# Late query projection of a graph transformer: split over two steps, buffers outside the gather ring, and a chunk loop unrolled 24 times

## The diff under test

It has two parts. The loop over chunks now has 24 chunks in its body and 4 turns in place of 6 and 16. The late queries move: their weights, rows and masks go to the message buffer and the second one-hot buffer, so the gather of chunk 2 waits only for a copy of the weights; blocks 0 to 12 stay ahead of the scores of chunk 0, the VectorE work of three more is put between the products of step 0, and the rest is put into the gaps of step 1 (three operations at each of 13 places of the statistics of chunk 0), with its TensorE and ScalarE parts spread over that step. From block 16 on VectorE does the first rescaling operation as well. The query loads of chunk 1 wait for 16 blocks (before: 25), and those of chunk 2 for all 25.

```diff
@@ -52,6 +53,8 @@
 ROW = 2 * D
 NX = 1280
 QB = 0
+TURN = 24
+FIRST, BEFORE = 13, 16
 NODES_FIRST = TE * CT // NB
 
 
...
@@ -123,13 +126,13 @@
         body(*chunks)
 
     peeled = 3
-    turns = (NCH - 1 - peeled) // 6
+    turns = (NCH - 1 - peeled) // TURN
     for k in range(peeled):
         step(0, k)
     with eng.Fori(0, turns) as turn:
-        for k in range(6):
+        for k in range(TURN):
             step(turn, peeled + k)
-    for c in range(peeled + 6 * turns, NCH + 2):
+    for c in range(peeled + TURN * turns, NCH + 2):
         step(0, c)
 
 
...
-        spare = kv[2][:, :, :].rearrange("p j f -> p (j f)")
-        late_rows = [spare[:, (3 + 2 * i) * D:(5 + 2 * i) * D].rearrange("p (i f) -> p i f", i=2) for i in range(2)]
-        late_masked = [spare[:, 7 * D + i * NT * NB:7 * D + (i + 1) * NT * NB].rearrange("p (t n) -> p t n", t=NT) for i in range(4)]
+        in_msg = msg[:, :, :].rearrange("p j f -> p (j f)")
+        in_onehot = onehot[1][:, :, :].rearrange("p j f -> p (j f)")
+        late_wq = in_onehot[:, 0:NT * D].rearrange("p (t n) -> p t n", t=NT)
+        late_rows = [in_onehot[:, (NT + 2 * i) * D:(NT + 2 * i + 2) * D].rearrange("p (i f) -> p i f", i=2) for i in range(2)]
+        pieces = [in_msg[:, k * NB:(k + 1) * NB] for k in range(8)] + [in_onehot[:, (NT + 4) * D + k * NB:(NT + 4) * D + (k + 1) * NB] for k in range(4)]
+        late_masked = [pieces[i * NT:(i + 1) * NT] for i in range(4)]
...
+                    if not ch.before(3):
+                        done = late_before(NBLK if ch.before(2) else BEFORE if ch.before(1) else NODES_FIRST)
                         for i in range(2):
                             sp.wait_ge(s["late_out"][i], 16 * ((done + 1 - i) // 2))
...
                     if isinstance(ch.turn, int) and ch.c == 2:
-                        pool.wait_ge(s["late_scaled"], late_before(NBLK) * (NT - 1))
-                        for i in range(2):
-                            pool.wait_ge(s["late_out"][i], 16 * ((late_before(NBLK) + 1 - (i + QB) % 2) // 2))
+                        pool.wait_ge(s["late_wq"], l + 1)
...
+                    if q == 0 and ch.before(1) and not ch.before(2):
+                        act.wait_ge(s["late_scaled"], (l + 1) * (3 * NBLK - BEFORE))
+                        for i in range(2):
+                            act.wait_ge(s["late_out"][i], 16 * ((late_before(NBLK) + 1 - i) // 2))
...
+                        a.activation(late_wq, wq, ACT.Copy).then_inc(s["late_wq"], 1)
+                        late_scale(0)
+                        for b in range(BEFORE):
+                            if b + 1 < BEFORE:
                                 late_scale(b + 1)
                             late_out(b)
-                            if b == 12:
+                            if b == NODES_FIRST:
                                 build_spread(ch, 0, True)
                                 build_spread(ch, 1, True)
                         query_out(ch, 0, True)
                         query_out(ch, 1, True)
+                    second = ch is not None and ch.before(1) and not ch.before(2)
+                    behind = iter(range(BEFORE, NBLK) if second else ())
+
+                    def late_outs(count):
+                        for b in itertools.islice(behind, count):
+                            late_out(b)
+
...
+                    late_outs(1)
                     if ch:
                         query_out(ch, 2, False)
+                        late_outs(1)
                         build_spread(ch, 3, False)
+                    late_outs(1)
...
                     if nxt:
                         build_spread(nxt, 0, False)
+                        late_outs(1)
                         build_spread(nxt, 1, False)
+                    late_outs(1)
...
-                        for b in late:
+                        pe.wait_ge(s["late_wq"], l + 1)
+                        for b in range(BEFORE):
                             late_query(b)
...
+                    second = ch is not None and ch.before(1) and not ch.before(2)
+                    behind = iter(range(BEFORE, NBLK) if second else ())
+
+                    def late_queries(count):
+                        for b in itertools.islice(behind, count):
+                            late_query(b)
+
                     if prev:
                         to_rows(prev, 0, "max_edges")
+                    late_queries(1)
                     if ch:
                         spread_queries(ch, 2, False)
                         turn_keys(ch, 2, False)
+                    late_queries(1)
...
                         sum_heads(ch, 3)
+                    late_queries(1)
                     if nxt:
                         for q in range(2):
                             spread_queries(nxt, q, False)
...
-                    dve.wait_ge(s["late_first"], n + 1)
+                    if b < BEFORE:
+                        dve.wait_ge(s["late_first"], l * BEFORE + b + 1)
+                    else:
+                        dve.wait_ge(s["late_masked"], (n + 1) * NT)
+                        yield v.tensor_scalar(x_b, late_masked[n % 4][0], rest[:, 0:1], None, ALU.mult).then_inc(s["late_scaled"], 1)
                     for t in range(1, NT):
-                        if t > 1:
-                            dve.wait_ge(s["late_scaled"], n * (NT - 1) + t - 1)
-                        v.scalar_tensor_tensor(x_b, late_masked[n % 4][:, t, :], rest[:, t:t + 1], x_b, ALU.mult, ALU.add).then_inc(s["late_scaled"], 1)
-
-                for b in late[0:3]:
-                    late_mask(b)
-                for b in late:
-                    late_scale(b)
-                    if b + 3 < NBLK:
-                        late_mask(b + 3)
+                        if b >= BEFORE or t > 1:
+                            dve.wait_ge(s["late_scaled"], scaled_before(b + 1) - (NT - t))
+                        yield v.scalar_tensor_tensor(x_b, late_masked[n % 4][t], rest[:, t:t + 1], x_b, ALU.mult, ALU.add).then_inc(s["late_scaled"], 1)
+
+                def late_work():
+                    for b in range(3):
+                        yield from late_mask(b)
+                    for b in late:
+                        yield from late_scale(b)
+                        if b + 3 < NBLK:
+                            yield from late_mask(b + 3)
+
+                late_ops = late_work()
+
+                def late_fill():
+                    while True:
+                        for _ in range(3):
+                            next(late_ops, None)
+                        yield
...
+                    begins = ch is not None and not ch.before(1)
+                    if begins:
+                        for _ in range(3 * 3 + 5 * FIRST):
+                            next(late_ops)
+                    late_left = prev is not None and not prev.before(1)
+                    if late_left:
+                        more = late_fill()
                     parts = stats(prev, more) if prev else iter(range(6))
                     for part in range(6):
                         next(parts)
                         if ch and part < NQ:
                             product(ch, part)
-                    for _ in more:
+                            if begins and part < BEFORE - FIRST:
+                                for _ in range(5):
+                                    next(late_ops)
+                    for _ in late_ops if late_left else more:
                         pass
+                    if late_left:
+                        dve.wait_ge(s["late_mm"], late_before(NBLK))
+                        dve.wait_ge(s["late_scaled"], (l + 1) * (3 * NBLK - BEFORE))
                     if prev:
```

More of the change, by code:

```diff
@@ L17 @@
+import itertools
 from contextlib import ExitStack
@@ L91, in __init__ @@
         self.l, self.turn, self.k = l, turn, k
-        self.c = turn * 6 + k
+        self.c = turn * TURN + k
         self.par, self.tri = k % 2, k % 3
         self.all = l * NCH + self.c
-        self.use = l * -(-(NCH - self.par) // 2) + (turn * 3 + k // 2)
-        self.use3 = l * -(-(NCH - self.tri) // 3) + (turn * 2 + k // 3)
+        self.use = l * -(-(NCH - self.par) // 2) + (turn * (TURN // 2) + k // 2)
+        self.use3 = l * -(-(NCH - self.tri) // 3) + (turn * (TURN // 3) + k // 3)
     def quarters(self, q):
@@ L810, in edge_semaphores @@
            "scores", "messages",
-           "summed", "added", "stat_steps", "pe_steps", "act_steps", "carry_init", "late_masked", "late_first", "late_scaled", "late_mm", "late_sb"]
+           "summed", "added", "stat_steps", "pe_steps", "act_steps", "carry_init", "late_wq", "late_masked", "late_first", "late_scaled", "late_mm", "late_sb"]
     s = {n: sem(n) for n in one}
@@ L860, in late_before, with scaled_before @@
             return l * len(late) + (b - QB)
+        def scaled_before(b):
+            return l * (3 * NBLK - BEFORE) + (2 * b if b <= BEFORE else 3 * b - BEFORE)
         def scores_t(ch):
```

(39 more changed lines are left out.)

## The program it belongs to

```python
def hgt_layer(x, ntype, src, dst, etype, Wk, Wq, Wv, Wa, pri, Watt, Wmsg, skip):
    k, q, v = (typed_linear(x, ntype, W).reshape(n, H, HD) for W in (Wk, Wq, Wv))
    k_e, q_e, v_e = k[src], q[dst], v[src]
    # kw, mv: k_e and v_e times the matrices of the edge's type, per head
    a = jnp.sum(kw * q_e, axis=-1) * pri.T[etype] / SQRT_D
    ea = jnp.exp(a - segment_max(a, dst)[dst])
    attn = ea / segment_sum(ea, dst)[dst]
    h = segment_sum((mv * attn[:, :, None]).reshape(-1, H * HD), dst)
    h = typed_linear(h, ntype, Wa)
    alpha = sigmoid(skip)[ntype][:, None]
    return h * alpha + x * (1.0 - alpha)
# two layers, then
x = layernorm(x + layers(x))
```

## Baseline

| what | before |
|---|---|
| time, median of 3 runs | 4552.72 us (4551.34 to 4553.63) |
| time of the profiled execution | 4550.12 us |
| its span in the trace | 4548.4 us |
| PE busy | 3727.5 us (82%) |
| DVE busy | 3517.7 us (77%) |
| ACT busy | 3193.5 us (70%) |
| POOL busy | 3120.1 us (69%) |
| gathers of POOL | 3224, 3066.2 us busy, 951 ns mean |
| idle of POOL ahead of them | 1064.4 us, of it "issue" 913.9 us |

### One profiled run, no edit

How to read it: one execution, slowest core, us unless ns; L and a number is a source line. 1 busy time by engine, 2 the same in 40 slices (tenths; PEclk the granted TensorE clock), 3 DMA queues, 4 the chain that set the end, 5 groups by cost and what they waited for, 6 DMA issues and landing times. The chain is left out here.

```text
span 4548.4 us, 126198 instructions
## 1 busy us (share of the span) xinstructions
PE 3727.5 (82%) x28306; PEld 3364.9 (74%) x28306; DVE 3517.7 (77%) x12402; ACT 3193.5 (70%) x7526; POOL 3120.1 (69%) x3300
## 2 busy tenths in 40 slices
PE   8887887888877878888898888887888887888887
PEld 6777777777777777777677777777777777777777
DVE  6787777777777777877777777777777777777786
ACT  4577777777777777777436777777777777777774
POOL 0477777777777777777205777777777777777773
PEclk9999999999999999999799999999999998999998
DMA  8866666666666676666367666666666666666662
GB/s 316 270 198 197 188 201 194 192 199 194 193 197 191 199 200 196 191 196 196 110 264 220 195 196 197 191 195 199 192 193 198 193 192 195 190 198 195 190 199 65
DMA packets 742417, 895.61 MB, mean 197 GB/s; under 512 B 120562, under 2 KB 597808, under 8 KB 741553
## 3 DMA queue, kind: packets, MB, share of 16 engines
q0 software_dynamic: 154752, 422.78, 32.7%
q1 hardware_dynamic: 571409, 457.20, 32.4%
q10 hardware_dynamic: 15392, 6.66, 0.5%
HBM read 794.81 MB, written 91.36 MB: 195 GB/s over the span
## 5 line engine op out<-in xcount | busy, mean ns | idle before, releaser
L940 POOL DMA_INDIRECT kv<-kv_table,edge_ix x3224 | 3066.2, 951 | 1064.4 <-issue 913.9
L1106 PE MATMUL bank<-edge_onehot,edge_msg 128*128 128x128 f32 x6448 | 954.8, 302 | 196.8 <-DVE edge_msg L1226 192.9
L1238 DVE TENSOR_TENSOR acc<-acc,bank 128x128 f32 x3224 | 917.6, 285 | 203.8 <-PE bank L1111 71.4
L1106 PEld LDWEIGHTS bank<-edge_onehot,edge_msg 128*128 128x128 f32 x6448 | 856.6, 211 | 225.4 <-issue 116.2
L972 ACT ACTIVATE edge_dist<-ramp,edge_ix 128x128 bf16<-128x128 f32 x3232 | 1020.9, 388 | 0.0
L1063 PE MATMUL bank<-edge_spread,edge_qw 128*128 128x128 f32 x6448 | 916.4, 288 | 7.9 <-ACT edge_spread L986 6.5
L998 ACT ACTIVATE edge_qe<-bank 128x512 f32<-128x512 f32 x808 | 475.7, 589 | 607.0 <-PE bank L1063 599.7
L1089 PE MATMUL bank<-edge_prod,head_sum 128*128 128x128 f32 x6448 | 901.4, 290 | 0.3
L1063 PEld LDWEIGHTS bank<-edge_spread,edge_qw 128*128 128x128 f32 x6448 | 828.3, 201 | 26.9 <-ACT edge_spread L986 7.4
L1089 PEld LDWEIGHTS bank<-edge_prod,head_sum 128*128 128x128 f32 x6448 | 806.7, 200 | 18.0 <-DVE edge_prod L1215 0.3
L1077 PE MATMUL bank<-ident,kv 128*128 128x128 f32 x3224 | 519.2, 286 | 230.9 <-DMA kv<-kv_table,edge_ix 229.6
(11 more groups left out here) (145 smaller groups left out, 3446.2 us busy)
## 6 DMA issues: line engine op xcount, KB each, us to landing
edge_qw<-queries SPq DMA_DIRECT2D x3232, 64.0 KB
edge_pl<-places SPq DMA_DIRECT2D x202, 512.0 KB
kv_table<-kv SPq DMA_DIRECT2D x100, 768.0 KB, 4.2
kv<-kv_table,edge_ix POOLq DMA_INDIRECT x3224
edge_em<-edge_masks SPq DMA_DIRECT2D x202, 192.5 KB
queries<-kv ACTq DMA_DIRECT2D x50, 128.0 KB
edge_tm<-tile_masks SPq DMA_DIRECT2D x202, 4.0 KB
acc<-in_x SPq DMA_DIRECT2D x6, 512.0 KB, 6.3
```

What stands on the lines that cost most here:

```text
L940: pool.indirect_dma_start(kv[ch.tri][:, j, :], None, table[:, :], bass.IndirectOffsetOnAxis(ap=ix[ch.tri][:, j:j + 1], axis=0)).then_inc(s ...
L1106: last = t_.matmul(ag_ps[q % 2][:, k * TE:(k + 1) * TE], msg[:, q * QT + k, :], onehot[ch.par][:, q * QT + k, :], start=True, stop=True)
L1238: v.tensor_tensor(acc[:, bass.ds(at[j], TE)], acc[:, bass.ds(at[j], TE)], ag_ps[q % 2][:, k * TE:(k + 1) * TE], ALU.add).then_inc(s["added ...
```

## On the chip

New time over old: 1.0032, so close to no change.

| what | before | after |
|---|---|---|
| time, median of 8 runs | 4552.08 us (4546.05 to 4556.95) | 4567.16 us (4562.83 to 4571.18) |
| ratio | | 1.0032, 95% interval 1.0023 to 1.0042 |
| time of the profiled execution | 4550.12 us | 4568.77 us |
| its span | 4548.4 us | 4567.0 us |
| DVE busy | 3517.7 us | 3528.8 us |

A forecast was written before the change was run, and what follows sets the result against it. The prediction took GpSimd's gathers to set the pace inside a layer. GpSimd resuming 8 us later in each of two layers gave +16 us, less 2 for the loop: +14, so 4566 us, slower by 0.3%, range 4540 to 4582.

The forecast's parts named there:

- GpSimd's gathers set the pace inside a layer: Inside a layer GpSimd's gathers follow each other at 1.25 us, 20 us a chunk; its message waits little exceed the issue gap.
- The loop part gives 1 to 3 us: Fewer loop turns, which cost VectorE 69.8 us from 300 to 2100 us, were to save only 1 to 3 us.
- a ring of three buffers that absorbs the turns: In the loop, the gather ring was to absorb VectorE's waits at the 15 turns, up to 6.1 us each.
- The stop at chunk 2 disappears, but GpSimd then waits for the messages of chunk 0: At a layer's start the 8.8 us gap at chunk 2 goes; GpSimd then resumes 8 us later than before.
- The chain from the last mask to the messages: In step 1: last mask 2468, last queries in DRAM 2474, then chunk 2 loads and spreading, messages of chunk 0 about 2485.
- VectorE's bubbles are filled: At a layer's start late query work fills VectorE's idle gaps; little of its work is removed and nine operations are added.
- The faster ending of the prediction: Last store done by 2463, GpSimd resumes 6 us earlier each layer, 4538 us; faster by over 0.2% had chance 0.2.
- TensorE's order is where the wait bites: In step 1 TensorE turns chunk 0's weights only after chunk 2's queries load (4.7 us), land and spread (some 4 more).

## Looking back

### Why the prediction was right, and where its terms were off

The prediction was 4566 us, slower by 0.3%; measured were 4567.16 us and 0.32%. The main cause is the one it named. GpSimd gathers the edges chunk by chunk (16 gathers each) into a ring of three buffers, and VectorE frees a buffer when it has written its messages. The change moves the last blocks of queries into step 1, the query loads of chunk 2 wait for the last of them, and TensorE turns (transposes) the softmax weights of chunk 0 only after it has spread two quarters of those loads. So the messages of chunk 0, which free the first gather buffer for chunk 3, come late. With those loads allowed to start after 16 blocks, and nothing else changed, the time was 4546.91 us against 4547.66 before, a ratio of 0.9997: the whole loss is this wait.

- *GpSimd's gathers set the pace inside a layer.* Right. From 300 to 2100 us GpSimd waited 24.8 us for messages before and 23.2 after, in 78 and 76 pieces whose usual 0.3 us is its own issue time. In both kernels it stops for more than 1.0 us only where a layer begins.

- *The loop part gives 1 to 3 us.* Not seen. VectorE's waits at loop turns fell from 69.8 to 14.7 us in that stretch, but the loop part alone took 1.0005 times the time of before (0.9996 to 1.0014). The reason given, a ring of three buffers that absorbs the turns, holds for the kernel before; the small gain on top of it was a guess.

- *The stop at chunk 2 disappears, but GpSimd then waits for the messages of chunk 0.* Right: 48 gathers run through and then one stop of 17.05 and 16.94 us follows in the two layers, where 6.21 and 6.48, and 9.08 and 4.44, had been.

- *The chain from the last mask to the messages.* The prediction put it on the clock of the kernel before: last mask 2468, last queries in DRAM 2474, messages 2485, GpSimd 8 us later a layer. The second layer began 8.83 us later in the changed kernel; with that taken off, the last mask stood at 2465.6, the loads began at 2473.2, and the messages came at 2482.4. GpSimd was later by 7.9 and 6.2 us, 14.1 in both layers and not 16. Each link was there, in its order; the steps after the last store took 9 us and not 11. The forecast had no term for TensorE's clock: the granted clock had fallen to 0.50 while TensorE stood, and the eight matmuls of a quarter took 2.04 us and not 1.06, which is at most 2.3 us of those 9 (an estimate).

- *VectorE's bubbles are filled.* Wrong in part, and it hid in the sum. VectorE was put to 74 operations of late work and then to the first product, which needs TensorE's and ScalarE's late queue to be empty too: a new bubble of 7.44 us stood there in the second layer and 7.8 in the first, while ScalarE waited for its own stores (3.26 us for one of them). The kernel with the loads of chunk 2 early has this bubble too, 7.84 us in the second layer, and gained nothing measurable: it had GpSimd at chunk 3 after 72.8 and 72.3 us, 0.8 and 2.6 earlier than before. That the bubble ate the gain is likely but not shown, as no run took it away. The faster ending of the prediction, 6 us earlier in each layer, needed GpSimd at chunk 3 after about 68 us; even with the wait for the last store taken away it did not come near.

- *TensorE's order is where the wait bites.* The prediction named it, and with the weights of chunk 0 turned ahead of the queries of chunk 2 GpSimd got on to chunk 3 8.7 and 8.4 us sooner in the two layers. But the time fell only to 1.0014 times that of before, since TensorE then stood 6.28 us ahead of the sums, VectorE's additions waited for those, and GpSimd stopped 4.3 and 4.4 us at chunk 4. An order of work moves such a wait by one step; the earlier load removes it.

What stays open: the late queries with the loop of 6 chunks took 1.0055 times the time of before, the whole change 1.0032 and, run again, 1.0037. With 12 chunks it was 1.0042, and the intervals overlap. The loop part, worth nothing measurable alone, seems to give back some microseconds once the late queries are in: with 6 chunks the restarts stopped GpSimd for 5.5 us in the launch, with 24 for 0 and 0.5. The rest of the 12 us between 1.0055 and 1.0032 has no cause shown; part of it is a later chunk 3 in the second layer, ahead of the loop.

### What to carry to other kernels

Work moved out of a start-up phase is only off the path if everything that waits for its *last* piece is off it too: follow the last store to the load that needs it, and from there down the in-order queue of the engine that consumes the load, as whatever stands behind it waits as well. Where one engine paces the kernel through a ring of buffers, price a change by when the first buffer comes free and not by how much idle time other engines lose: 55 us of VectorE's waits went away in one layer here for nothing. And let a load wait for the blocks that it reads, not for all.

### What the runs showed of the hardware

A restart of the loop held VectorE up by 4.65 us on average (69.8 us in 15 turns) with 6 chunks in the body and by 4.9 us (14.7 in 3) with 24. With the late queries it was 4.4 us with 6 chunks (65.9 in 15), 4.7 with 12 (33.0 in 7) and, in the changed kernel run again, 4.4 with 24 (13.2 in 3). So no dependence on the length of the body is to be seen here; single restarts between 300 and 2100 us took 3.5 to 6.6 us.

The gathers themselves were slower beside the late work. GpSimd and VectorE of the changed kernel, from the timeline:

```profile
2456.83 0.95 POOL L947 DMA_INDIRECT kv<-kv_table,edge_ix  x1 [0.30 <-issue]
2457.54 0.36 DVE L1243 TENSOR_SCALAR x_t<-edge_msg,rest 128x256 f32<-128x256 f32 x1
...
2459.54 1.73 POOL L947 DMA_INDIRECT kv<-kv_table,edge_ix  x1 [0.30 <-issue]
2460.11 0.34 DVE L1243 TENSOR_SCALAR x_t<-edge_onehot,rest 128x256 f32<-128x256 f32 x1
...
2471.13 1.94 POOL L947 DMA_INDIRECT kv<-kv_table,edge_ix  x1 [0.30 <-issue]
2472.18 0.33 DVE L1243 TENSOR_SCALAR x_t<-edge_msg,rest 128x256 f32<-128x256 f32 x1
```

A gather mostly takes 0.95 us. In this layer two of those that the new operation of VectorE (TENSOR_SCALAR) overlapped took 1.73 and 1.94, a third 1.32. Apart from a layer's first gather, none took over 1.3 us without such an overlap, in any of the eight traces. But not each was hit: the first one shown stayed at 0.95 with the operation in its last quarter, and the operation at 2469.55 left both of its neighbours at 0.95. The 48 gathers of three chunks took 64.2 us and not 60. It cost nothing here, as GpSimd waited for the messages behind them anyway.

The Trainium skill, "SBUF — State Buffer", section "SBUF: two separate sides", says that an operation of VectorE in a two-port mode locks GpSimd out of a shared port, so that the descriptors of its DMAs are not written meanwhile. The trace agrees in part: the stretched gathers overlap the single-source f32 operation, which took 0.34 us where the two-source one on the same shape took 0.48. Against it stands that they grew by 0.8 and 1.0 us, more than the operation lasted, and that the gather of 1.94 us should have been through at 2472.08, just before the operation began at 2472.18. No run took that operation away, so this cause is argued and not shown.
